# Attention in a fused transformer block: order of TensorE's value products and the flags' sum, order of small VectorE steps, one semaphore more

## The edit

In the attention TensorE now runs all fifteen slots ahead of its wait for the marks and the sum, and the scores of the next head follow the sum without products between them. ScalarE's exponentials are spread over 17 counts in place of 18, so the last comes one count earlier. VectorE copies the next guess (`aim`) ahead of the threshold search and signals the threshold itself (`chosen`), on which ScalarE's masking now waits in place of the marks. VectorE normalises behind tile index 1 in place of 2. In the ranking stage semaphores are allocated in another order.

```diff
-EXP_SPAN = 18
+EXP_SPAN = 17
...
# TensorE, score
                 pe.matmul(low[:, 0:HALF], q_, ks[o][:, 0:HALF], start=True, stop=True).then_inc(scored, 1)
-                if t == 0 and last:
-                    for i in range(SLOTS - LATE_SLOTS + 1, SLOTS):
-                        slot(s - 2, p, i)
...
# TensorE, step
-                for i in range(SLOTS - LATE_SLOTS):
+                for i in range(SLOTS):
                     if now and i == 2:
                         wait(pe, peaked, s + 1)
                         wait(pe, normed, s - 2)
...
                     pe.matmul(psS[0:1, FLAG_AT:FLAG_AT + QT + 1], k.ones[0:QP, 0:1], bad[:, :], start=True,
                               stop=True).then_inc(flag_sum, 1)
-                if last:
-                    slot(s - 2, p, SLOTS - LATE_SLOTS)
-                for t in range(QT):
-                    if ahead:
+                if ahead:
+                    for t in range(QT):
                         score(s, p, o, t, now, late, last)
-                    elif last and t == 0:
-                        for i in range(SLOTS - LATE_SLOTS + 1, SLOTS):
-                            slot(s - 2, p, i)
...
# ScalarE
-                        wait(act, flagged, 2 * s - 1)
+                        wait(act, chosen, s)
...
# VectorE, search
-                link.after(dve.tensor_tensor(raw[:, :], te[o][:, :], kth[:, :], ALU.add), 9)
+                dve.tensor_tensor(raw[:, :], te[o][:, :], kth[:, :], ALU.add).then_inc(chosen, 1)
...
# VectorE, step
-                    if old and t == 2:
+                    if old and t == 1:
                         normalise(s, p)
...
-                if late:
-                    order()
-                    search(l, o)
                 if ahead:
                     stat = k.stat[:, bass.ds(s + 1, 1), 0, :].rearrange("p a t -> p (a t)")
                     dve.tensor_copy(aim[:, :], stat).then_inc(aimed, 1)
                 if late:
+                    order()
+                    search(l, o)
+                    wait(dve, chosen, s)
```

More of the change, by code:

```diff
@@ L229, in rank @@
         pt = ps("r_pt", [NT, TP])
[L230 to L237, removed]
+        scattered = [sem(f"r_scattered{u}") for u in range(LAPS)]
+        (weighted, maxed, max_turned, max_one, max_all, sum_one, sum_all, probbed, prob_turned, prob_out, prob_stored, prob_in,
+         indexed, compared, added, taken, started, blanked, cleared, row_counted) = (sem("r_" + x) for x in (
+             "weighted", "maxed", "max_turned", "max_one", "max_all", "sum_one", "sum_all", "probbed", "prob_turned", "prob_out",
+             "prob_stored", "prob_in", "indexed", "compared", "added", "taken", "started", "blanked", "cleared", "row_counted"))
+        x_in, centred, squared, varied, rooted, normed, summed, meaned, gated, gtb_made = (sem("r_" + x) for x in (
+            "x_in", "centred", "squared", "varied", "rooted", "normed", "summed", "meaned", "gated", "gtb_made"))
+        laid = [sem(f"r_laid{u}") for u in range(LAPS)]
         k.used = (*scattered, *laid, x_in, centred, squared, varied, rooted, normed, summed, meaned, gated, gtb_made)
@@ L1022 @@
 R_AT, PEAK_AT, FLAG_AT = 1104, 1280, 1408
-LATE_SLOTS = 3
 OWN = 4
-EXP_SPAN = 18
+EXP_SPAN = 17
 assert CHUNKS * CT == QT and FLAG_AT + QT <= 1536
@@ L1072, in attend @@
         (scored, evacuated, aimed, windowed, flagged, flag_sum, settled, masked, act_masked, filled, exped, valued, o_out,
-         folded, normed, peaked, peak_turned, peak_cut, peak_stored, o_stored) = (sem("a_" + x) for x in (
+         chosen, folded, normed, peaked, peak_turned, peak_cut, peak_stored, o_stored) = (sem("a_" + x) for x in (
              "scored", "evacuated", "aimed", "windowed", "flagged", "flag_sum", "settled", "masked", "act_masked", "filled",
-             "exped", "valued", "o_out", "folded", "normed", "peaked", "peak_turned", "peak_cut", "peak_stored",
+             "exped", "valued", "o_out", "chosen", "folded", "normed", "peaked", "peak_turned", "peak_cut", "peak_stored",
              "o_stored"))
```

## The program it belongs to

```python
attn = jnp.einsum('bhqd,bhkd->bhqk', q, k) * SCALE      # Mn = 1097 rows and columns
top_k = Mn // 8                                          # 137
kth = jax.lax.top_k(attn, top_k)[0][..., -1:]
attn = jnp.where(attn >= kth, attn, -jnp.inf)
attn = jax.nn.softmax(attn, axis=-1)
x_attn = jnp.einsum('bhqk,bhkd->bhqd', attn, v)
```

## The kernel as it stood

| | |
|---|---|
| time before, median of 3 | 10730.66 us (10694.36 to 10737.01) |
| the profiled execution's own time | 10726.99 us |
| its span | 10725.3 us |
| VectorE (DVE) busy | 8630.9 us, 80% |
| TensorE (PE) busy | 8027.7 us, 75% |
| ScalarE (ACT) busy | 7589.9 us, 71% |
| one head in mid attention (normalising at 4999.77 and at 5050.00 us) | 50.2 us |

### Its profile

One profiled execution on the slowest core, in us unless ns is written; L12 is line 12 of the kernel. 1 busy time (PEld: TensorE's weight loads), 2 busy tenths in 40 slices (PEclk: granted clock), 3 DMA queues, 4 the chain that ended last, 5 costly groups with the idle time before them and its releaser, 6 DMA issues. The chain is left out here.

```text
span 10725.3 us, 166394 instructions
## 1 busy us (share of the span) xinstructions
PE 8027.7 (75%) x45265; PEld 5243.5 (49%) x45265; DVE 8630.9 (80%) x26258; ACT 7589.9 (71%) x12361; POOL 2345.1 (22%) x1944
## 2 busy tenths in 40 slices
PE   6777688857768788787788787885766787543998
PEld 6666455534434444444444444443433444443887
DVE  7888566659999999999999999998988999553333
ACT  5767222239879999999999999997977899221222
POOL 4666221210000000000000000000000000576766
PEclk9999866656556666666666666665656666555555
DMA  3332011100000000000000000000000000442111
GB/s 107 90 90 84 22 24 27 27 25 14 17 13 18 15 20 18 15 19 19 15 18 19 16 18 18 16 19 13 16 15 13 16 16 15 93 106 69 50 54 38
DMA packets 669924, 352.17 MB, mean 33 GB/s; under 512 B 587281, under 2 KB 605680, under 8 KB 665056
## 3 DMA queue, kind: packets, MB, share of 16 engines
q1 hardware_dynamic: 607920, 242.84, 10.3%
q0 software_dynamic: 58624, 60.72, 2.1%
q10 hardware_dynamic: 2384, 37.11, 0.9%
HBM read 200.20 MB, written 147.72 MB: 32 GB/s over the span
## 5 line engine op out<-in xcount | busy, mean ns | idle before, releaser
L1185 PE MATMUL a_psT<-a_qt,a_kt 74*122 74x366 bf16 x3456 | 1563.7, 452 | 777.3 <-ACT a_pT L1266 622.8
L1350 DVE MAX8 a_near<-a_below 122x8 f32<-122x219 f32 (+1 forms) x5760 | 1768.8, 373 | 0.1
L1188 PEld LDWEIGHTS a_psT<-a_weigh,a_drops 122*122 122x122 bf16 x10368 | 1579.6, 191 | 210.0 <-issue 16.3
L1266 ACT ACTIVATE a_pT<-a_psT 122x732 f32<-122x732 f32 (+1 forms) x1920 | 1372.0, 715 | 361.9 <-PE a_psT L1188 345.2
L1343 DVE SCALAR_TENSOR_TENSOR a_below<-a_s,a_te,a_signs 122x1097 f32<-122x1097 f32 x1152 | 1547.1, 1353 | 79.0 <-remote 74.8
L1274 ACT ACTIVATE a_junk<-a_s,a_aim 122x1097 bf16<-122x1097 f32 x1152 | 1377.0, 1203 | 289.3 <-DVE a_s L1417 289.3
L1188 PE MATMUL a_psT<-a_weigh,a_drops 122*122 122x122 bf16 x10368 | 1532.8, 274 | 11.4 <-issue 11.4
L1201 PE MATMUL a_psO<-a_pT,a_v 122*32 122x366 f32 x6912 | 1409.3, 701 | 0.0
L1274 ACT ACTIVATE a_signs<-a_s,a_te 122x1097 bf16<-122x1097 f32 x1152 | 1401.9, 1220 | 4.9 <-DVE a_te L1335 4.9
L1274 ACT ACTIVATE a_junk<-a_s,a_te 122x1097 bf16<-122x1097 f32 x1152 | 1387.6, 1207 | 0.0
L1515 POOL DMA_DIRECT2D a_dst<-o x15 | 13.8, 918 | 6118.9 <-DMA o<-a_o 6118.9
(11 more groups left out here) (375 smaller groups left out, 14383.3 us busy)
## 6 DMA issues: line engine op xcount, KB each, us to landing
xbuf<-r_blank ACTq DMA_DIRECT2D x16, 1990.6 KB
e_xg<-xbuf SPq DMA_DIRECT2D x56, 568.8 KB, 4.1
r_bc<-pr SPq DMA_DIRECT2D x16, 1372.0 KB, 7.1
a_k<-kT SPq DMA_DIRECT2D x384, 51.5 KB
a_q<-qT SPq DMA_DIRECT2D x384, 51.5 KB
a_kt<-kT SPq DMA_DIRECT2D x384, 51.5 KB
a_qt<-qT SPq DMA_DIRECT2D x384, 51.5 KB
r_xt<-in_x SPq DMA_DIRECT2D x16, 784.0 KB
```

The lines of the kernel that those rows point to most:

```text
L1185: pe.matmul(out[:, x, 0:CW], kt[q][:, u * QP:(u + 1) * QP], qt[q][:, c * CW:(c + 1) * CW], start=True, stop=False)
L1188: mm = pe.matmul(out[:, x, t * QP:(t + 1) * QP], drops[:, c * CT + t, u * QP:(u + 1) * QP], weigh[:, :], start=False, stop=t == CT - 1)
L1266: act.activation(pT[j % RING][:, 0:w, :], psT[(q + j) % 2][:, 0:w, 0:CW], ACT.Exp).then_inc(exped, 1)
L1350: mx = dve.max(near[:, t, g, :], below[t % 3][:, EDGES[g]:EDGES[g + 1]])
```

## Expected

VectorE was taken to set the pace in the attention. From 10730.7 us, 117.5 us of waits came off, giving 10613; with 15 us kept back the forecast was 10628 us, range 10575 to 10715.

## Timing with the edit

The edit saved 1.5% of the run time.

The kernel after takes 10576.28 us (median of 5, 10558.15 to 10585.43); the kernel before, on the same chip, 10737.01 us (10694.36 to 10752.81). The ratio is 0.9848, 95% interval [0.9826, 0.9869]: 1.5% less, where 1.0% less was forecast. Applied to the 10730.66 us that the forecast started from, the ratio gives 10568 us, just under its range.

A forecast was written before the change was run, and what follows sets the result against it.

The forecast's parts named there:

- This step of the prediction: Next head's first score tile: with TensorE's value products moved out, VectorE's waits for the high half, 117.5 us, should nearly all go.
- The sum's first term: VectorE's waits for the high half of tile 0 over 128 heads: 117.5 us, taken off 10730.7 us.
- The 15 us held back: Attention: 15 us added back for heads in which the flags' sum now waits for the last products.
- the worry: The flags' sum, now behind the last exponential and its products, may wait for the last products; 15 us kept back.
- no work of weight is added: Claim about the whole change: it adds no work of weight; no us given.
- ScalarE's part: Attention: ending slots ahead of the sum and normalising earlier free most of ScalarE's 0.56 and 1.12 us waits.
- TensorE's clock: Flags' sum: TensorE at its lower clock was one possible cause of a 1.5 us wait per head; slower had 0.11.
- the way to the other side: VectorE's wait for the flags' sum before its last mask: if 1.5 us a head, near 10810 us; slower had 0.11.
- The first half's 0.74 us: VectorE's wait before tile 0's low half: 0.74 us in one head, left standing, mostly looking like its own flags branch.

## Looking back

### Why the gain was larger than predicted

**What the time came from.** The kernel went from 10737 to 10576 us, ratio 0.9848 [0.9826, 0.9869]. The main cause is that TensorE's value products no longer stand between the two halves of the first score tile: the way on VectorE from the first half to the second fell from 204.7 to 77.7 us over 126 heads, 127 of the 169 us that the trace gained. With TensorE's new order alone that same piece fell by the same 127 us, and with the old order put back it was there again (215.2 us). This step of the prediction held. The new order of the ranking stage's semaphores was not taken back by itself, but the kernel before with only TensorE's new order and the early normalising reached ratio 0.9840 [0.9819, 0.9860] without it.

**The sum's first term was short.** The prediction took 117.5 us for it, the idle time that the page books to that wait. The start-to-start time fell by 127 us. The records say why: in a head that waits, VectorE's 0.08 us record for the accumulated maximum stands ahead of the idle time and is not in it; without the wait the next evacuation begins with it. Over 122 waits that is the missing 10 us. A wait's cost is better read from start to start.

**The 15 us held back did not come.** The prediction kept them for heads in which the flags' sum, TensorE's sum of the marks that VectorE needs before its last mask, waits for the last products. In the kernel after the way from the first mask to the flags' copy is 265.6 us over 126 heads, as before (265.5 us): no head waits. This is the work of the early normalising. With TensorE's order alone the copy was late by 46.8 us in all; with the early normalising added the delay was gone. ScalarE's waits for TensorE fell with it, from 264.6 to 85.5 us. So the worry was right for that half of the change and wrong for the whole.

**A term was missed: the guess's copy, 22 to 27 us.** The prediction said that no work of weight is added and gave nothing for what moves on VectorE. VectorE's copy of the next head's guessed thresholds went from behind the marks, where it held up the first mask by 0.11 us, into a pause of 0.10 us in which VectorE waited for its own last search; there it was free, and the pause even shrank by 0.07 us. That is 12.7 + 14.3 us in the table. Of the 12.7 us some 4 us would have come from the early normalising as well: with TensorE's order and the early normalising, but the copy in its old place, 8.2 + 14.3 us were missing. Alone, this one edit gave ratio 0.9974 [0.9960, 0.9988].

**Two small terms.** The evacuation of tiles 5 to 8, which holds a wait for ScalarE's counts, lost 4.7 us, and the stretch with the repairs 9.8 us. Of the latter, 10.7 us are the wait ahead of the four repairs, which fell from 48.2 to 37.5 us; VectorE waits there for all masks, and ScalarE, who makes five of the nine, is earlier. With TensorE's order and the early normalising alone that wait was 37.2 us too, so it is not the masking on the threshold; that ScalarE's earlier masks are the reason is argued from four waits and was not tested by itself.

Together: 127 + 27 + 10 + 5 = 169 us, against 102 us forecast (117.5 less 15). The mechanism of the first term was right. What failed was the sum: that term was 10 us too small, the 15 us were held back for a wait that never came, and under "no work of weight is added" 42 us of smaller savings got no term.

**ScalarE's part.** The prediction said that freed ScalarE could follow a VectorE of 49.3 us a head; the median head took 49.05 us, and 50.5 before. It said so of the early normalising in passing, and that edit turned out to be the hinge. Alone it gave nothing (ratio 1.0005 [0.9990, 1.0019]), for VectorE still waited for TensorE between the two halves (205.6 us). Taken out of the changed kernel it cost 1.3% (ratio 0.9975 [0.9963, 0.9988]): TensorE's transpose of the peaks was late (165.9 us idle ahead of it, none in the changed kernel), ScalarE's exponentials waited 246.6 us in place of 75.8 us, and VectorE waited 99.5 us for ScalarE's counts at the ninth tile. With the span of 18 and the masking behind the marks it was worth less: added to TensorE's new order alone it took the ratio from 0.9901 to 0.9840.

**TensorE's clock** moved with these edits and is a rival that the prediction named only for the way to the other side. The mean granted clock was 0.639 to 0.650 of full speed before, 0.655 to 0.657 after, and 0.637 to 0.642 with the late normalising put back. The clock alone is not the gain: the kernel before with early normalising ran at 0.654 to 0.660 and took the same time as before, and the changed kernel with the span of 18 ran at 0.661 to 0.668 and took the same time as at 17. Whether a part of ScalarE's shorter waits under the early normalising comes from the clock and not from the transpose's place is not separated.

**The span of 17 counts** (ScalarE's exponentials spread over 17 of its counts in place of 18) **and the masking on the threshold** (in place of the marks) did nothing measurable in the changed kernel: each put back, the 126 heads took 6494.9 and 6496.0 us for 6494.2 us. The span looks even like a hazard. With TensorE's old order put back and all else changed the kernel was slower than before, ratio 1.0100 [1.0076, 1.0124]: ScalarE asks for the last slot while TensorE still waits for the marks (ScalarE waits 3.31 us in one head) and has its remaining counts behind that wait. That this is the span's doing is read from the timeline; the old order was not run with the span alone changed. With TensorE's new order and late normalising the span gave 0.9949 where the span of 18 gave 0.9901. There it moved VectorE's loss from the flags' copy to the counts, and ScalarE now also waited 55.9 us for a chunk's products; which of ScalarE's waits makes the difference is not separated.

**The first half's 0.74 us were rightly left standing**, as VectorE's own branch, though the head read was one of the dearer kind: the wait is 0.7 us or more in under half of the heads and about 0.4 us in most others, 80.8 us over 126 heads, for a branch that is paid in every head. With the flags' copy one mask earlier the idle time was nearly gone (16.0 us) and the changed kernel fell from ratio 0.9848 to 0.9772 [0.9748, 0.9796], 10493 us, the lowest time measured. The same edit on the kernel before gave nothing (1.0007 [0.9990, 1.0024]): the 88 us by which the copy came earlier went into longer waits for TensorE's first half (54 us) and second half (35 us), which the last products hold up there.

### What to carry to other kernels

When one wait is taken away from the engine that sets the pace, look for the next one before summing: the early normalising and the earlier flags' copy were each worth nothing on the kernel before. Once TensorE's order had changed, the first was worth 0.6% without the other edits and 1.3% with them, and the second, with the early normalising in, 0.8%. Read what a wait costs from start to start of the same instructions over all rounds, in pieces that add up to the whole; the booked idle time was 117.5 us where the start-to-start time fell by 127 us, and the table of pieces also found the 22 to 27 us of a moved copy that the forecast had not looked for. Put small work of an engine where it waits for its own result, and put a flag's copy far enough ahead of its branch that queued work covers the reading of the register and the branch.

### What the runs showed of the hardware

A branch on a loaded value holds up VectorE though nothing else is late. In the records of the head shown 0.30 us go to the load of the flag into a register, 0.07 us to the compare and branch, and from its end to the next record 0.48 us; the evacuation begins 1.61 us behind the start of the flags' copy. This price depends on which copy of the loop's body runs. The loop holds eight heads' steps one after another. In the first four of the eight the evacuation begins 1.57 to 1.69 us behind the flags' copy, and in the last four 1.25 to 1.28 us, in all 14 turns of the loop, before as after, but for the four heads with a repair; in the last four the gap behind the branch is 0.14 us. In the heads that are written out ahead of the loop and behind it, most take 1.12 to 1.18 us. The Trainium skill, "Runtime: NRT & Kernel Launch", section "Instruction fetch mechanics", says that a taken branch whose target lies outside the part of the instructions held at the time must wait for a fetch of it. The trace agrees in that the price goes by the place in the program, and in that the longer gap stands right behind the branch in all four dearer places in the kernel before and in three in the kernel after (medians of 0.45 to 0.47 us). No run here shows that it is the fetch.

VectorE's sequencer runs ahead of the engine: with the flags' copy one mask earlier it loaded the flag and branched while one mask ran and another was still to begin, and the engine did not pause (flags' copy at 5035.45, masks from 5035.53, evacuation at 5036.93). That fits the same skill's "Perfetto Trace Analysis", section "DVE / Act Engine Instruction (TENSOR_ADD, Activation, etc)", by which an instruction of this engine passes through a queue and the sequencer goes on to the next once it is pushed.
